# A conv and attention network on one core: offset convolution on 32-row tiles, window copies shared by two engines, long fillers in the recurrent steps, row tents computed earlier

**Trace summary.** How to read it: one execution, slowest core, us unless ns; L and a number is a source line. 1 busy time by engine, 2 the same in 40 slices (tenths; PEclk the granted TensorE clock), 3 DMA queues, 4 the chain that set the end, 5 groups by cost and what they waited for, 6 DMA issues and landing times.

```text
span 141.5 us, 3050 instructions
## 1 busy us (share of the span) xinstructions
PE 122.2 (86%) x1142; PEld 88.6 (63%) x1143; DVE 75.0 (53%) x156; ACT 73.2 (52%) x134; POOL 23.9 (17%) x36
## 2 busy tenths in 40 slices
PE   6987989989686887299889977999999998999882
PEld 5565756679422425193288866797889877767650
DVE  0289883369152342830599829959787004326232
ACT  3354785272040404990895795995985560256000
POOL 8991000029200000000080030230500000000000
PEclk9999999999999999959999999999999999999965
DMA  4533000001000000000000000000000000000002
GB/s 124 129 78 75 0 0 5 0 0 33 5 5 17 14 2 2 0 5 0 0 0 0 0 5 0 5 0 5 0 2 5 0 5 2 0 0 2 5 0 83
DMA packets 2654, 2.16 MB, mean 15 GB/s; under 512 B 1290, under 2 KB 2346, under 8 KB 2632
## 3 DMA queue, kind: packets, MB, share of 16 engines
q0 software_dynamic: 464, 0.67, 2.4%
q1 hardware_dynamic: 1880, 0.78, 2.1%
q10 hardware_dynamic: 288, 0.41, 0.9%
HBM read 1.60 MB, written 0.26 MB: 13 GB/s over the span
## 4 chain that ended last, share of the span: by engine, by line
PE 58%; DVE 21%; ACT 11%; issue 7%; DVEq 1%; another core or an unknown queue 0%; ACTq 0%
PE ps L464 11%; DVE smat L885 6%; PE ps L944 6%; PE ps L860 5%; PE ps L479 3%; PE ps L471 3%; PE ps L958 3%; PE ps L1276 3%; PE ps L284 2%; PE ps L483 2%; PE ps L968 2%; ACT tx L819 2%; DVE smatT L691 2%; ACT smatT L923 2%; DVE tx L793 2%
## 5 line engine op out<-in xcount | busy, mean ns | idle before, releaser
L464 PE MATMUL ps<-cst 128*128 128x256 f32 x82 | 21.8, 394 | 2.5 <-remote 1.2
L923 ACT ACTIVATE smatT<-ps 128x1536 f32<-128x1536 f32 x12 | 17.4, 1452 | 10.0 <-PE ps L944 9.6
L885 DVE TENSOR_TENSOR smat<-ty,tx 128x1536 f32<-128x1536 f32 (+1 forms) x14 | 21.0, 1524 | 2.1 <-ACT tx L819 2.0
L944 PE MATMUL ps<-cst,smat 128*128 128x128 f32 x144 | 17.9, 274 | 1.5 <-DVE smat L885 1.0
L464 PEld LDWEIGHTS ps<-cst 128*128 128x128 f32 x82 | 14.6, 191 | 6.8 <-issue 5.1
L944 PEld LDWEIGHTS ps<-cst,smat 128*128 128x128 f32 x144 | 15.9, 140 | 2.7 <-DVE smat L885 2.5
L958 PE MATMUL ps<-smatT,xt 128*32 128x96 f32 x384 | 10.4, 249 | 1.4 <-ACT samp L915 1.2
L968 PE MATMUL ps<-samp,wc 128*128 128x128 f32 x72 | 11.0, 291 | 0.0
L958 PEld LDWEIGHTS ps<-smatT,xt 128*32 128x32 f32 x384 | 7.9, 109 | 3.5 <-ACT smatT L923 2.0
L968 PEld LDWEIGHTS ps<-samp,wc 128*128 128x128 f32 x72 | 8.9, 190 | 1.6
L860 PE MATMUL ps<-cst,xwin 128*128 128x128 f32 (+1 forms) x48 | 7.3, 322 | 2.8 <-DVE xwin L728 2.8
(11 more groups left out here) (196 smaller groups left out, 199.9 us busy)
## 6 DMA issues: line engine op xcount, KB each, us to landing
cst<-in_cst ACTq DMA_DIRECT2D x1, 276.0 KB, 3.8
x<-in_x SPq DMA_DIRECT2D x2, 128.0 KB, 3.2
ew<-in_L_ffn_weight POOLq DMA_DIRECT2D x4, 64.0 KB, 2.3
ew<-in_L_ffn_weight POOLq DMA_DIRECT2D x1, 256.0 KB, 4.2
out<-fin SPq DMA_DIRECT2D x2, 128.0 KB, 1.7
cst<-in_cst ACTq DMA_DIRECT2D x1, 129.0 KB, 3.3
w<-in_L_ffn_ffn_w SPq DMA_DIRECT2D x2, 64.0 KB
a<-in_L_conv_w SPq DMA_DIRECT2D x1, 64.0 KB
```

The costliest lines, as they stand in the source:

```text
L464: nc.tensor.matmul(ps[:, bank, 0:N], weights, data, start=True, stop=True)
L885: return nc.vector.tensor_tensor(smat[:, n % 3, BP * part.start:BP * part.stop, :].rearrange("p u (g r c) -> p (u g) r c", g=DG, c=W), ty[ ...
L923: nc.scalar.activation(smatT[:, n % 2, :, :, :].rearrange("p k g n -> p (k g n)"), ps[:, bank:bank + 3, :].rearrange("p b n -> p (b n)"), ...
L944: last = nc.tensor.transpose(ps[:, bank + u // BP, (u % BP) * P:(u % BP + 1) * P], smat[:, n % 3, u, :], ident)
```

**Timings so far.**

| | before |
|---|---|
| median of 3 runs | 143.07 us (141.8 to 145.13) |
| profiled execution, its own time | 143.37 us |
| its span, first to last instruction | 141.5 us |
| TensorE busy | 122.2 us, 86% |
| VectorE busy | 75.0 us, 53% |
| ScalarE busy | 73.2 us, 52% |
| POOL busy | 23.9 us, 17% |
| chain that ended last | PE 58%, DVE 21%, ACT 11%, issue 7% |

**Task.**

```python
# layer 2: at most 33 steps, each with one of 19 sets of weights, chosen by the data
op = jnp.argmax(h[0, 0, :NOPS])
h = jnp.where(p['am'][op], y, h)          # y: attention over the 256 pixels
z = jax.nn.relu(h @ p['w1'][op] + p['b1'][op]) @ p['w2'][op] + p['b2'][op]
h = jnp.where(p['fm'][op], z, h)
# layer 3: deformable convolution, 3 by 3 taps, 2 groups
xr = jax.nn.relu(x)
om = lax.conv_general_dilated(xr, w_off, ...) + b_off     # 32 -> 54 channels
o1, o2, m = jnp.split(om, 3, axis=1)
mask = jax.nn.sigmoid(m)
ys = off_y + base_y; xs = off_x + base_x                  # sampling points
sampled = (bilinear samples of xr at ys, xs) * mask
out = jnp.einsum('bgcphw,ogcp->bohw', sampled, wr) + b    # then batch norm
```

**Patch.**

1. The offset convolution reads `xwin` directly. Each of nine taps is its own product with a contraction of 32 channels, for each image pair bp (rows 32*bp) and each j (64 output channels in their own column half), so 72 products on eight tiles of 32 rows and 64 columns. bp has its own PSUM bank. The center tap comes first and covers all 256 pixels; taps to the left or right have 240. The 24 copies and the clearing of `xs` are gone. `woff` has nine taps on all four partition blocks.
2. Evictions of the convolution are four of 256 elements, two on ScalarE and two on VectorE. The window copies of half image 1 move from ScalarE to VectorE, the other three stay on ScalarE. TensorE's order between the convolution and the tent products is new, as shown.
3. The bases of the row offsets are shifted by half a window (1.5), so the test of the fit needs no pass of its own.
4. Fillers: `keep_long(n, bank)` is new, with 512 columns. The 37 small ones ahead of the steps become 18 and three long ones; the two in `start` go and three long ones follow the products of a step; FILL becomes (0, 1); the norm's two in `finish` become four long ones.
5. Row distances, and their abs, are computed two half images ahead; POOL does them first for half image 1.
6. The attention of the recurrent steps has fewer and wider products (queries and keys 512 columns, sums in one go), which shifts the places of all code behind it.

```diff
-OMBANK = (0, 1)
-WINBANK = (2, 5)
+OMBANK = (4, 0)
+WINBANK = (5, 1)
...
-FILL = (2, 2)
+FILL = (0, 1)
+LONG = 3
...
-        woff = sb("woff", [P, K, OPAD])
-        omc = sb("omc", [P, J, F])
+        woff = sb("woff", [P, TAPS, OPAD])
+        omc = sb("omc", [P, BP, N])
...
-        xs = sb("xs", [P, J, BP, H + 4, W])
...
+            def sums_of_all():
...
+                        last = nc.tensor.matmul(ps[C * bp:C * bp + C, 2, :].rearrange("c (j n) -> c j n", j=J), ones,
+                                                probsT[:, bp::BP, mh, :], start=(mh == 0), stop=(mh == NH - 1))
...
+            else:
+                for bank, w in ((0, wq_), (2, wk_)):
+                    nc.tensor.matmul(ps[:, bank, :], w, u[:, :], start=True, stop=True).then_inc(S("proj"), 1)
...
+        def keep_long(n, bank):
+            for _ in range(n):
+                nc.tensor.matmul(ps[:, bank, :], meanm, cst[:, 0:2 * N], start=True, stop=True)
...
-                keep_clock(2, 7)
...
+                keep_long(LONG, 7)
...
-                norm_pe(pe, 3, lambda j: (sem("b_x"), j + 1), 2)
+                norm_pe(pe, 3, lambda j: (sem("b_x"), j + 1), 0)
+                keep_long(LONG + 1, 5)
...
-                    dve.wait_ge(sem("c_u"), j + 1)
-                    spread(nc.vector.tensor_copy, j, 1, "c_xsd")
...
+        def column_distances(eng, jh, done):
+            eng.tensor_tensor(tx[:, jh, :, :], offset_x(jh), gridx, ALU.subtract).then_inc(sem(done), 1)
+        def row_distances(eng, jh, done):
+            eng.tensor_tensor(disty[:, jh, :, :], offset_y(jh), gridy, ALU.subtract).then_inc(sem(done), 1)
...
-            distances(nc.gpsimd, 1, "p_dx", "p_dy")
+            row_distances(nc.gpsimd, 1, "p_dy")
+            column_distances(nc.gpsimd, 1, "p_dx")
...
+        def abs_rows(act, jh):
+            if jh == 1:
+                act.wait_ge(sem("p_dy"), 1)
+            else:
+                act.wait_ge(sem("s_dy"), jh)
+            nc.scalar.activation(disty[:, jh, :, :], disty[:, jh, :, :], ACT.Abs).then_inc(sem("p_ay"), 1)
+        def abs_columns(act, jh):
+            if jh == 1:
+                act.wait_ge(sem("p_dx"), 1)
+            else:
+                act.wait_ge(sem("s_dx"), jh)
+            nc.scalar.activation(tx[:, jh, :, :], tx[:, jh, :, :], ACT.Abs).then_inc(sem("p_ax"), 1)
...
-                    later_distances(jh + 1)
+                    column_distances(nc.vector, jh + 1, "s_dx")
                 elif ki == 1 and jh + 1 < J * NH:
                     sigmoid_mask(dve, link, jh + 1)
+                    if jh + 2 < J * NH:
+                        row_distances(nc.vector, jh + 2, "s_dy")
...
+            abs_rows(act, 1)
...
-                    abs_later(act, jh + 1)
+                    abs_columns(act, jh + 1)
                 elif ki == 1 and jh + 1 < J * NH:
                     relu_later(act, jh + 1)
+                elif ki == 2 and jh + 2 < J * NH:
+                    abs_rows(act, jh + 2)
...
-            pe.wait_ge(sem("f_xt"), DG * (J * NH - 1))
+            pe.wait_ge(sem("f_xta"), DG * (J * NH - 1))
             keep_clock(2, 0)
             transposes(0)
-            pe.wait_ge(sem("f_xt"), DG * J * NH)
...
-            for row in (1, 2 + H):
-                nc.gpsimd.memset(xs[:, :, :, row, :], 0.0).then_inc(sem("zero_x"), 1)
-            for edge in (0, W - 1):
-                nc.gpsimd.memset(xs[:, :, :, 2:2 + H, edge:edge + 1], 0.0).then_inc(sem("zero_x"), 1)
...
-                if g < K:
-                    nc.scalar.activation(woff[rows, :, 0:OCH], taps[:, g, :, :], ACT.Copy).then_inc(sem("c_wa"), 1)
+                nc.scalar.activation(woff[rows, :, 0:OCH], ps[0:C, 2, 0:TAPS * OCH].rearrange("c (t o) -> c t o", o=OCH),
+                                     ACT.Copy).then_inc(sem("c_wa"), 1)
...
+            def channels_first(bp):
+                act.wait_ge(sem("c_omc"), bp + 1)
+                nc.scalar.activation(omc[:, bp, :], ps[:, bp, 0:N], ACT.Copy).then_inc(sem("c_oma"), 1)
...
-            windows(0)
+                keep_windows(lambda o, i: nc.scalar.activation(o, i, ACT.Copy), jh, WINBANK[jh % NH], "f_xta")
             channels_first(0)
-            windows(1)
+            channels_first(2)
             exp_mask(0)
             tent_y(act)
-            channels_first(1)
+            windows(0)
             abs_x(act)
             relu_x(act)
+            windows(2)
+            windows(3)
             for jh in range(1, J * NH):
                 exp_mask(jh)
-            windows(2)
-            windows(3)
...
-            keep_warm(37, 7)
+            keep_warm(18, 7)
+            keep_long(LONG, 7)
...
-            pe.wait_ge(sem("c_u"), 1)
-            window_transposes(0, WINBANK[0]).then_inc(sem("c_xt"), 1)
             pe.wait_ge(sem("c_u"), J)
+            for tap in (CENTER, *range(CENTER), *range(CENTER + 1, TAPS)):
+                ki, kj = tap // K, tap % K
+                to, frm, n = max(0, 1 - kj), max(0, kj - 1), W - abs(kj - 1)
+                for bp in range(BP):
+                    rows = slice(C * bp, C * bp + C)
+                    for j in range(J):
+                        o = ps[OPAD * j:OPAD * j + OPAD, bp, 0:N].rearrange("o (r c) -> o r c", c=W)
+                        last = nc.tensor.matmul(o[:, :, to:to + n], woff[rows, tap, :],
+                                                xwin[rows, j, XTOP - 1 + ki:XTOP - 1 + ki + H, frm:frm + n],
+                                                start=(tap == CENTER), stop=(tap == TAPS - 1), skip_group_check=True)
+                    if tap == TAPS - 1:
+                        last.then_inc(sem("c_omc"), 1)
+            def positions_first(h):
+                for bp in range(BP):
+                    if h == 0:
+                        pe.wait_ge(sem("c_omd" if bp % 2 else "c_oma"), bp // 2 + 1)
+                    last = nc.tensor.transpose(ps[:, OMBANK[h], bp * P:(bp + 1) * P], omc[:, bp, h * P:(h + 1) * P], ident)
+                last.then_inc(sem("c_om"), 1)
+            window_transposes(0, WINBANK[0], range(6))
+            positions_first(0)
+            window_transposes(0, WINBANK[0], range(6, 12)).then_inc(sem("c_xt"), 1)
+            positions_first(1)
             window_transposes(1, WINBANK[1]).then_inc(sem("c_xt"), 1)
-            def positions_first(j):
-                pe.wait_ge(sem("c_omcs"), j + 1)
-                for h in range(NH):
-                    for i in range(2):
-                        c0 = i * N + h * P
-                        last = nc.tensor.transpose(ps[:, OMBANK[j], (2 * h + i) * P:(2 * h + i + 1) * P],
-                                                   omc[:, j, c0:c0 + P], ident)
-                last.then_inc(sem("c_om"), 1)
-            for j in range(J):
-                pe.wait_ge(sem("c_xsa"), copies(j, 0))
-                pe.wait_ge(sem("c_xsd"), copies(j, 1))
-                for ki in range(K):
-                    for s in range(2):
-                        last = nc.tensor.matmul(ps[OPAD * s:OPAD * s + OPAD, j, :], woff[0:C * K, ki, :],
-                                                xs[0:C * K, j, s::2, ki + 1:ki + 1 + H, :].rearrange("p g r c -> p g (r c)"),
-                                                start=(ki == 0), stop=(ki == K - 1))
-                    if j == 1 and ki == 0:
-                        positions_first(0)
-                last.then_inc(sem("c_omc"), 1)
-            positions_first(1)
-            pe.wait_ge(sem("c_u"), J)
-            for jh in range(NH, J * NH):
-                pe.wait_ge(sem("f_xt"), DG * (jh - 1))
-                window_transposes(jh, WINBANK[jh % NH]).then_inc(sem("c_xt"), 1)
+            pe.wait_ge(sem("f_xta"), DG)
+            window_transposes(2, WINBANK[0]).then_inc(sem("c_xt"), 1)
             pe.wait_ge(sem("c_fitp"), 1)
             nc.tensor.transpose(ps[0:1, 0, 0:P], fitm[:, 0:1], ident).then_inc(sem("c_fitt"), 1)
-            keep_clock(5, 1)
+            keep_clock(2, 4)
+            pe.wait_ge(sem("f_xtd"), DG)
+            window_transposes(3, WINBANK[1]).then_inc(sem("c_xt"), 1)
+            keep_clock(4, 4)
...
+            for bp in (1, 3):
+                dve.wait_ge(sem("c_omc"), bp + 1)
+                nc.vector.tensor_copy(omc[:, bp, :], ps[:, bp, 0:N]).then_inc(sem("c_omd"), 1)
...
-            sigmoid_mask(dve, link, 0)
             offsets(2)
             offsets(3)
             dve.wait_ge(sem("c_oms"), 4)
-            mid = (SROWS - 1) / 2
-            link(nc.vector.tensor_scalar(fit[:, :, :], om[:, :, 0, :], -mid, None, ALU.add))
-            nc.vector.tensor_reduce(fitm[:, 0:1], fit[:, :, :], AX.XY, ALU.max,
+            nc.vector.tensor_reduce(fitm[:, 0:1], om[:, :, 0, :], AX.XY, ALU.max,
                                     apply_absolute_value=True).then_inc(sem("c_fitp"), 1)
+            dve.wait_ge(sem("c_xt"), 2)
+            keep_windows(nc.vector.tensor_copy, 1, WINBANK[1], "f_xtd")
+            sigmoid_mask(dve, link, 0)
```

110 lines of the change are left out of this document (48 added, 62 removed).

**Estimate beforehand.** No engine bounds it throughout; the chain of waits hops between TensorE, VectorE, ScalarE and issue. From 143.37 us, -2.55 + 0.25 - 3.55 + 0.45 - 1.05 = -6.45 gives 136.9 us, range 135.0 to 140.3.

**Effect.** Run time went down by 3.7%.

The changed kernel takes 137.29 us (median of four runs, 137.09 to 137.45), the kernel before 142.85 us in the runs beside it: a ratio of 0.963, 95% interval 0.957 to 0.969. It is faster by more than 2%. The forecast was 136.9 us with a range of 135.0 to 140.3, so it held. The profiled execution took 137.45 us with a span of 135.6. Some executions of these kernels are over 1.5% longer than the fastest one of the same kernel; ratios and intervals leave them out, medians and ranges don't.

What follows compares the result with a forecast made beforehand.

Steps and rivals of the forecast that it cites:

- Step 1: Start to first recurrent product: fewer fillers, then VectorE's ebcol copy ends last; product at 36.1 instead of 38.64, -2.55 us.
- the least gain: Bound for the first recurrent product: the sequencer follows the fillers as now (0.42 + 0.83 after them), product at 36.9.
- Step 2 and finish: Second recurrent step and norm: one filler fewer gains 0, three long fillers delay the norm's first product; +0.25 us.
- the walk: TensorE's sequencer leaving three nested loops: begins at the norm's last release and takes the same time as before.
- Exit: Loop exit after the norm: time unchanged, 0 us; four long fillers cover it, so clock 1.00 is expected behind it.
- Convolution: Offset convolution up to first offsets: eight tiles at once, products in 4.0 us, offsets after 5.2 instead of 8.76; -3.55 us.
- The rival with four tiles: Convolution: column halves of a row group take turns, 7.7 us, in all 140.6; chance 0.10, shared with supply-bound.
- Offsets to first eviction: First offsets to first eviction of transposed weights: fillers, not VectorE, still end last; 10.75 against 10.28 us, +0.45.
- Tents two ahead: Twelve-product loop: row distances (0.37, twice) and ScalarE's abs (0.33) move to where their engine waits; -1.05 us.
- End: Tail after the statistics: not edited, 0 us; its low clock of 0.51 costs about 1 us, which another phase may save.
- Jumps that miss: Two attention jumps and loop exit each wait for one 1.13 us instruction packet: +3.4, 140.3 us; chance 0.05.

Runs made afterwards that it cites:

- The longer memset: Changed kernel with one more memset, of 768 elements of a spare tensor, on POOL ahead of that of xt: 137.26 us.
- the halves in turn: Changed kernel with the same 72 convolution products reordered, all of image half j=0 first, then all of j=1: 140.32 us.
- the half rows: Changed kernel with eight of the nine convolution taps computed for half of the image rows only, same number of instructions: 135.36 us.

**Why the prediction was right, and where it was right by luck.**

**Step 1: size right (-2.48 for -2.55), mechanism wrong.** The step that failed is "What ends last is then VectorE's copy of ebcol". I saw that copy end at 35.7, a product start some time later, and took the one for the cause of the other. The longer memset refutes it. The semaphore on which TensorE waits there is raised by the copies of `gwt` already. In the kernel before, the sequencer gates; the bound that I listed as the least gain had it with too late a start. In the changed kernel the three long fillers hold the array until the sequencer is through or 0.1 us longer. "The array is free at" 35.65 was thus the term to build on: counted from the first filler it is 4.69 us, and 4.81 were measured. That the sum came out is luck.

**Step 2 and finish: +0.41 for +0.25.** The cause is as forecast, three long fillers that hold the array past the arrival of x (the variant with two gets the time back). I took the 0.25 of the second image half as the one that starts the walk; the 0.36 of the first is nearer to what was measured.

**Exit: right in time, reason not confirmed.** The walk takes the same time. "Four long fillers cover the walk, so I expect clock 1.00" came true, but with the fillers of before and a gap of 2.79 us the clock was 1.00 there as well. What made it fall in the kernel before stays open.

**Convolution: right in size and mechanism.** 3.99 us for 4.0, and the way to the offsets 5.28 for 5.2. The rows on four 32-row and four 32-column tiles were enough to tell eight. The rival with four tiles had a fair price: 140.32 us measured with the halves in turn, for 140.6. That the array and not the supply bounds the products was left to chance in the prediction and is settled by the half rows.

**Offsets to first eviction: +0.52 for +0.45, mechanism half wrong.** "The fillers, not VectorE, still end last" is true of the last two only, and these start when ScalarE's copies of the last window end. That wait was missing from my sum. Three of the four fillers ahead of it cost nothing; the two behind it cost 0.8 us.

**Tents two ahead: -0.63 for -1.05, the term that was mis-sized.** The first gain (0.33 before the second eviction) came in full. The failed step is "All three move to where their engine waits": the distances did, but ScalarE's earlier abs also started POOL's pass earlier, beside the column distance and the next product on VectorE. Each such product took 1.98 us instead of 1.75, so 0.37 became 0.15, twice. With that pass on ScalarE the loop is 37.67 us, 1.00 less than before, nearly the forecast. I had cited the Trainium skill (SBUF — State Buffer, two separate sides), by which VectorE and GpSimd lock each other out, for the memset, where it decided nothing, and did not ask it about the three passes on POOL that the change moves. The trace agrees with it at the memset: the copy of 16 partitions takes 3.13 us and ends 0.07 us behind it. At the product it agrees only in part: the rows of POOL's pass and of the product overlap by 1.11 us (82.10 to 83.21), and the product is 0.23 us longer, where a block for the whole of POOL's row would have cost 1.1. Spans on POOL are rough, so what the pass holds, and for how long, stays open.

**End: -0.22 for 0.** The clock stayed at 1.00 where it was 0.51 before. I had put the cost of the low clock in that stretch at about 1 us, and that was right: from the statistics to the end of VectorE's last addition it takes 20.88 us instead of 21.82. The output transfers gave most of it back. First the kernel before, then the changed one:

```profile
138.06 0.48 DVE L1521 SCALAR_TENSOR_TENSOR fin<-ps,bn,x 128x256 f32<-128x256 f32 x1 [1.11 <-PE ps L1353]
138.57 1.19 SPq L1123 DMA_DIRECT2D out<-fin  x2
138.91 0.48 DVE L1521 SCALAR_TENSOR_TENSOR fin<-ps,bn,x 128x256 f32<-128x256 f32 x1 [0.37 <-PE ps L1353]
```
```profile
131.86 0.92 DVE L1537 SCALAR_TENSOR_TENSOR fin<-ps,bn,x 128x256 f32<-128x256 f32 x2 [0.59 <-PE ps L1365]
132.37 1.47 SPq L1142 DMA_DIRECT2D out<-fin  x2
```

At half clock the two additions are 0.85 us apart and SyncE issues the second transfer in 0.34 us; at full clock they are 0.43 apart and the second issue takes 1.04 us. From the last addition to the end of the span it is 2.85 us instead of 2.14. The variants with clock 1.00 up to the last addition have this too (0.87 to 1.38 us for the second issue), those at half clock don't.

**Rival "Jumps that miss": right not to choose it, but badly priced.** I gave 1.13 us for a missed jump, the time of one packet. The runs show 2.5 to 3.7 us, and more through the clock behind it. By an estimate from these, three misses would have given 144 to 148 us and not 140.3; the variant with two has 146.1. Three of twelve variants hit it, two of them by the same filler edit and one that was built for it. The argument that the jumps of the kernel before cost 0.83 and 0.91 said nothing about jumps to other places. By the Trainium skill (Runtime: NRT & Kernel Launch, instruction fetch mechanics) a jump out of the loaded window stalls for a fetch; in the changed kernel no jump shows it, in three variants one or both do. Which places are safe I could not derive: with the old fillers the first step's jump passes in 0.35 us and the second step's stalls, and both skip the same code. Whether the place of the jump or its time decides is not separated.

So all eight stretches came out within half a microsecond of the forecast, three of them (step 1, the exit's clock, the fillers before the tents) for another reason than the one given, and the end by two changes that nearly cancel.

**What to carry to other kernels.**

A wait that ends near the start of an instruction need not be its release: read which semaphore is awaited and who raises it first, and look at the sequencer's own instructions in the gap. Fillers are part of the schedule: they cost what they reach past the release, another number of them ahead of a jump went with a stall of 2.6 us in it, and a row that merges several of them can hide a wait in its midst. When work is moved to an idle place on one engine, follow what it triggers on the others, here a pass on POOL that took 0.23 us from each of two products on VectorE.

**What the runs showed of the hardware.**

- The jump over the attention code on TensorE lasted 0.34 to 0.47 us where no 16 KB instruction packet began during it, and 2.5 to 3.7 us where one did. 128 products in code that is never run cost 8.8 us (137.3 to 146.1, one run).
- Eight tiles of 32 rows and 64 columns worked beside each other: 72 products, 29.5 us one after another, in 3.99 us; with the two halves in turn 6.92 us. An instruction took 13.9 ns, with shorter products 8.6 ns.
- A gap of 2.8 us ahead of the same place went with half clock in one kernel and full clock in another. What a gap does to the clock can't be told from its length alone here.
- VectorE's product of 1536 elements took 1.98 us when it started while POOL's pass was under way, 1.76 when that pass started in its midst and 1.75 when it was absent; POOL's own pass of 288 elements took 1.19 us alone and up to 2.6 beside VectorE.
- SyncE issued the second of two output transfers in 0.34 us when it came 0.85 us behind the first, and in 0.87 to 1.38 us when it came 0.43 us behind.
